# Two half pairs in flight: SyncE gates the last context loads of a perceiver layer on earlier landings

**Profile.** How to read it: one execution, slowest core, us unless ns; L and a number is a source line. 1 busy time by engine, 2 the same in 40 slices (tenths; PEclk the granted TensorE clock), 3 DMA queues, 4 the chain that set the end, 5 groups by cost and what they waited for, 6 DMA issues and landing times.

```text
span 275.5 us, 5379 instructions; the slowest of 8 cores (273.7 to 275.5 us)
## 1 busy us (share of the span) xinstructions
PE 243.5 (88%) x2164; PEld 162.0 (59%) x2164; DVE 104.6 (38%) x318; ACT 82.9 (30%) x225; POOL 31.4 (11%) x101
## 2 busy tenths in 40 slices
PE   0389999998789779879999998999999899999992
PEld 0378556655455546545566655656655589999650
DVE  0622121242133214111433443243141468859752
ACT  1004122121113131111121121122311257776562
POOL 7200000000000000000000001300000195000000
PEclk9999999999999999998999999999999999999998
DMA  6999999999999999999999999999999980000004
GB/s 169 304 331 326 331 333 350 333 328 340 332 339 337 347 323 347 333 335 340 347 333 352 328 343 339 343 333 343 333 339 324 296 256 26 2 2 1 2 1 152
DMA packets 8520, 75.59 MB, mean 274 GB/s; under 512 B 1072, under 2 KB 1328, under 8 KB 3504
## 3 DMA queue, kind: packets, MB, share of 16 engines
q1 hardware_dynamic: 8496, 75.26, 81.9%
HBM read 74.20 MB, written 1.05 MB: 273 GB/s over the span
## 4 chain that ended last, share of the span: by engine, by line
DMA 50%; PE 43%; DVE 2%; ACT 2%; issue 1%; SPq 1%; ACTq 0%
DMA K<-ctx 37%; PE CT_PS L1074 15%; DMA WA<-wa 10%; DMA X<-x 3%; PE S_PS L1304 2%; PE CT_PS L1199 2%; PE S_PS L1099 2%; PE CTX_PS L1138 2%; PE GEN_PS L1304 1%; PE GEN_PS L1160 1%; ACT XN L1022 1%; PE PT_PS L1112 1%; PE CTX_PS L1146 1%; DVE STATS L451 1%; PE C_PS L1104 1%
## 5 line engine op out<-in xcount | busy, mean ns | idle before, releaser
L1074 PE MATMUL CT_PS<-K,KEYW 128*64 128x256 f32 x1024 | 125.3, 387 | 12.9 <-DMA K<-ctx 12.3
L1074 PEld LDWEIGHTS CT_PS<-K,KEYW 128*64 128x64 f32 x1024 | 71.2, 138 | 48.2 <-issue 15.0
L491 DVE TENSOR_REDUCE NEGMAX<-S_PS 128x1 f32<-128x257 f32 x32 | 13.5, 420 | 92.7 <-PE S_PS L1099 92.7
L875 ACT ACTIVATE PR<-S_PS,NEGMAX 128x257 f32<-128x257 f32 x32 | 15.3, 477 | 98.4 <-DVE NEGMAX L491 98.4
L868 ACT COPY CT<-CT_PS 128x256 f32<-128x256 f32 x32 | 12.0, 374 | 48.0 <-PE CT_PS L1074 48.0
L412 POOL COPY PL<-PR 128x1 f32<-128x1 f32 x32 | 5.9, 184 | 179.6 <-DVE PR L501 175.5
L1099 PE MATMUL S_PS<-CT,QB 128*128 128x257 f32 x64 | 21.7, 421 | 0.1
L1099 PEld LDWEIGHTS S_PS<-CT,QB 128*128 128x128 f32 x64 | 9.6, 190 | 9.9 <-issue 9.6
L1138 PE MATMUL CTX_PS<-PT,C 128*64 128x64 f32 x256 | 14.5, 234 | 0.0
L1112 PE MATMUL PT_PS<-CONSTS,PR 128*128 128x128 f32 x64 | 14.0, 300 | 0.0
L1112 PEld LDWEIGHTS PT_PS<-CONSTS,PR 128*128 128x128 f32 x64 | 6.5, 141 | 12.5 <-issue 8.8
(11 more groups left out here) (272 smaller groups left out, 284.6 us busy)
## 6 DMA issues: line engine op xcount, KB each, us to landing
K<-ctx SPq DMA_DIRECT2D x25, 2048.0 KB, 25.8
K<-ctx SPq DMA_DIRECT2D x12, 1024.0 KB, 23.6
K<-ctx SPq DMA_DIRECT2D x4, 512.0 KB, 24.1
X<-x SPq DMA_DIRECT2D x1, 1024.0 KB, 7.4
QUERYW<-queryw SPq DMA_DIRECT2D x1, 1024.0 KB, 10.9
out<-XN SPq DMA_DIRECT2D x4, 256.0 KB, 2.5
WA<-wa SPq DMA_DIRECT2D x1, 784.0 KB, 28.0
TAPB<-taps SPq DMA_DIRECT2D x1, 616.0 KB, 23.0
```

Of the source, the lines that this page charges most:

```text
L491: V.reduce_max(NEGMAX[:, i % 2:i % 2 + 1], S_PS[i % 2][:, 0:NKV], AX.X, negate=True).then_inc(max_made, 1)
L875: A.activation(PR[:, i % 2, :], S_PS[i % 2][:, 0:NKV], ACT.Exp, bias=NEGMAX[:, one], scale=1.0, accum_out=SUMS[:, one]).then_inc(exp_made, 1)
L1074: last = mm(CT_PS[i % 2][c * LKV:(c + 1) * LKV, 0:KMAIN], WKV[:, e, :], K[:, i % SLOTS, e, c, :], start=e == 0, stop=e == EC - 1)
```

**Starting point.**

| | us |
|---|---|
| median of 3 runs (276.83 to 277.4) | 277.23 |
| the profiled execution | 277.27 |
| its span, slowest core (8 cores: 273.7 to 275.5) | 275.5 |
| TensorE busy in the span | 243.5 (88%) |
| its waits for K, 11 of them, the longest 2.0 | 12.3 |
| its wait for WA | 0.6 |

**Task.**

```python
x = x + xattn(layernorm(x), ctx)       # x (64, 32, 1024), ctx (64, 257, 1024)
x = x + hydra_block(layernorm(x))      # down to 128, two two-way state space layers, up to 1024
x = x + lora_experts(layernorm(x))     # 4 experts of rank 16, the best 2

def xattn(Q, K, Wq_d, W_qk, Wkv_d, Wv_u):          # 16 heads, for each of the 64 rows
    C_q, C_kv = Q @ Wq_d, K @ Wkv_d                # (64,32,128), (64,257,64)
    q = (C_q @ W_qk).reshape(64, 32, 16, 64)
    attn = softmax(einsum('bnhl,bkl->bhnk', q, C_kv) / 8)
    V = (C_kv @ Wv_u).reshape(64, 257, 16, 64)
    return einsum('bhnk,bkhd->bnhd', attn, V)
```

**Modification.** From pair 26 on, a load is issued only when an earlier one has landed: each half of pair i waits for the same half of pair i-1, which stands two places ahead in the queue. Of the quarters of pair 31 the first two wait for the first half of pair 30, the last two for its second half. Nothing else changes; the weights behind pair 31 are issued in the same order, with no gate of their own.

```diff
+            def half_landed(i, half):
+
+                return 16 * (i // SLOTS + 1 - (half * WHOLE) // SLOTS)
+
             def load_pair(i):
 
                 wait(sp, ct_filled, i - SLOTS + 1)
...
                 n = EC // pieces
                 for piece in range(pieces):
+                    if i > WHOLE:
+
+                        sp.wait_ge(k_loaded[(i - 1) % SLOTS][piece * PARTS // pieces], half_landed(i - 1, piece * PARTS // pieces))
                     sp.dma_start(K[:, i % SLOTS, piece * n:(piece + 1) * n, :, :], context_rows(i, piece * n, n)).then_inc(loaded[piece], 16)
```

**Effect.** Slower: a run takes 2.0% more time than it did.

| | before | after |
|---|---|---|
| median, us | 277.31 (276.83 to 278.01, 4 runs) | 283.13 (282.86 to 284.39, 4 runs) |
| ratio, 95% interval | | 1.0205 [1.0177, 1.0233] |
| span of the slowest core, us | 275.5 | 281.4 |
| spans of the 8 cores, us | 273.7 to 275.5 | 277.8 to 281.4 |

The change costs 5.8 us (283.13 - 277.31). Ratios here leave disturbed runs out and medians do not, so between runs the ratio is what is compared.

A forecast was written before the change was run, and what follows sets the result against it. The prediction took the DMA queue (337 to 341 GB/s) and TensorE as almost equal limits. With gates adding about 0 and the WA wait gone, 277.2 - 0.6 = 276.6 us, range 275.4 to 279.0.

The forecast's parts named there:

- added cost about 0: At the twelve gates on context loads: 3.1 us of cover less 1.7 us turn-round leaves 1.4 us, so no time added.
- turn-round: At a gate, the time while a half is landed, noticed and replaced; estimated at 1.7 us.
- The slowest DMA engine is never starved: At the gates: 1.4 us is left for DMA engines that run unevenly, so the slowest always has work.
- The other side that I named: At twelve gates: slow engine changes or turn-round above 3.1 us; queue empty 0.2 us each, about 279.5 us; slower given 0.31.
- The gain: Behind the context loads: WA lands near 217, ahead of TensorE at 217.8, so its 0.60 us wait goes.
- start WA together: At WA: gated DMA engines no longer run ahead into later tables, the reading given for 2.0 us of WA's 4.4 us.

**Why the prediction was wrong.**

I forecast 276.6 us, 0.6 faster, with a range to 279.0. The kernel took 283.13 us, ratio 1.0205 [1.0177, 1.0233]: slower, and outside the range.

**The main cause.** With two half pairs in flight, 2 MB, the DMA queue of this kernel can't hold its rate. A gate here is SyncE's wait, before it issues a load of context, for an earlier half pair to land; in the gated stage the slowest core moved 287 GB/s where the same core had moved 336. With the same twelve gates set one place further ahead, so that three halves (3 MB) were in flight, the rate was 327 GB/s on the slowest core and the ratio to before 1.0000 [0.9961, 1.0039]; with four, 1.0004 [0.9974, 1.0034]. TensorE had been busy for 35.99 of the 36 us from 174 to 210, so it had no slack to absorb late context: its waits for it grew from 1.2 to 6.2 us on one core.

**The step that failed** was the price of a gate, "added cost about 0". I took 1.7 us for the turn-round, from a 256 KB store that landed in 2.5 us, set it against the 3.1 us of the half still in flight, and found 1.4 us to spare. The trace after has 7.1 us for two halves whose transfer is 6.2 us, 0.9 us lost for each pair. The store runs at the very end, when the queue is otherwise empty: it priced an idle queue (and a store, where the gates hold loads), and the gates stand where all eight cores load at 279 to 298 GB/s each. The Trainium skill, "DMA: Bandwidth & Descriptors", section "Latency and other measured facts", gives an HBM access latency of 0.2 us on average and 2 us at high load; no run here measured that latency by itself, but the gap between the idle and the loaded price goes the same way.

**"The slowest DMA engine is never starved"** was the other half of that price, and it is open whether it failed too, as the trace doesn't tell the engines apart. A gate opens only when the last of the 16 engines has landed its part of the half, so engines that finish first may run out of work. The Trainium skill says on the same page, section "Why a DMA increments its semaphore by 16 and not by 1", that the engines finish independently and the semaphore counts them; the trace agrees, with 1.5 us between the first and the last engine on a half even under the gates. Add that to the turn-round of 1.7 us and the 3.1 us of cover are already used up. This sum is an argument from the trace, and it explains only 0.1 us of the 0.45 us that a gate cost; a gate that opens before the last engine has landed was not tried.

**A cost that I left out** is the first drain. Some four pairs were in flight before and one may be after, so at the first gate the queue empties before it is refilled. With the gate on pair 31 alone, the last of the 32, the kernel took 278.54 us, 1.3 us more than before (ratio 1.0046 [1.0010, 1.0082], so 0.3 to 2.3 us), and the DMA share, the mean busy share of the 16 DMA engines, was 0.59 for 3 us. With 0.9 us for each of the five pairs that follow, 1.3 + 4.5 = 5.8 us, which is what was measured. So close a match is luck, as the first term alone is 2 us wide; the two were not measured apart in one kernel.

**The other side that I named** was a queue left empty at each gate, 0.2 us each and 279.5 us in all. The direction was right and the mechanism in part: DMA engines did stand idle more (share 0.95 on core 4 and 0.88 on core 6, from 0.99), but busy ones moved less too. The size was wrong: per gate the loss was about 0.45 us.

**Right:** the DMA engines did come closer. The first and the last engine on a half of pair 28 were 5.2 us apart before and 1.5 after on core 4; on core 7, from whose rows I had worked, they were 2.9 and 3.2 us apart before.

**The gain was not there to be had.** I counted 0.60 us for TensorE's wait for WA, the first weights behind the context, because it stood in the chain of core 7. But core 4 had the same span, 275.5 us, and no wait for WA. The reading behind the 0.60 us was off as well. I put the last quarter of the context at 213.9 us, from the median of four quarters, and so WA 4.4 us behind it; on core 7 it landed at 214.9 and WA 3.5 us behind it. Nor did the engines then "start WA together": after the change its first and last engine were still 4.2 us apart on the slowest core, and it landed 3.6 us behind the last quarter, at 224.5 us. With three halves in flight WA was issued 15 us later than before, no wait for it was left on the slowest core, and the ratio was 1.0000. Its interval, 0.4% to either side, would still hide 0.6 us (0.2%); no gain was seen.

**What it was not.** It was not the late issue of the weights: WA was issued at 213 us after the change, at 190 before, but issued at 205.7 us with three halves in flight it cost nothing, and at 207.9 us with pair 31 alone gated 1.3 us in all. It was not the gates as such, since twelve of them on earlier landings cost nothing, and SyncE issued 0.02 us behind each landing. It was not TensorE's clock: core 4 was granted 0.77 of full speed between 204 and 210 us, which of the two levels, 2.4 and 1.2 GHz, is 2.8 of 6 us at the lower one, after it had been idle for 1.2 to 2.0 of each 6 us from 186 to 204. But core 5, granted 0.999 over its whole span, ended 5.7 us later than before (280.8 against 275.1), and core 6 kept 1.00 over 174 to 210 us and ended 5.5 us later (280.9 against 275.4), with its queue at 284 GB/s:

```profile
174.00:210.00 36.00, 31.62 (x280) 19.44 (x278) 10.81 (x34) 9.00 (x26) 4.14 (x13) 1.00 0.88 284
```

**What stays open:** why busy DMA engines moved less. At a share of 0.95, 287 GB/s on core 4 are 302 for a full share, against 339 before (336 at 0.99). So idle engines are under a third of the loss of rate there, and slower packets the rest. On core 6 it is the other way: 284 GB/s at a share of 0.88 are 323 for a full share, and idle engines are most of the loss. On core 4 not every packet slowed: the median 8 KB packet between 174 and 210 us took 309 ns before and after, and the mean rose from 378 to 432 ns, so a part of them took much longer. No run separates whether those wait for their descriptors, for the memory or for the other cores.

**What to carry to other kernels.**

Do not price a limit on what is in flight by a lone transfer at the end of the kernel; here 2 MB were too few and 3 MB enough. The trace shows which it is: with 3 and 4 MB in flight a half took 9.3 and 12.5 us from issue to landing, just what those bytes need at 338 and 336 GB/s, and with 2 MB 7.4 us where its bytes need 6.2. The time under a deep queue doesn't tell how much is needed: the 23.6 us of before, times the rate, are only the 8 MB that were in flight. Leave room for the spread of the 16 engines, and count one drain for the first gate. A wait in the chain of the slowest core is worth only what the next slowest core allows: look whether the other cores have it too.

**What the runs showed of the hardware.**

- A DMA share near 1 is no measure of rate. Core 4, in the changed kernel, has two windows in a row at 1.00 and 0.99 with 249 and 281 GB/s, where it had 336 at 0.99 before:

```profile
174.00:180.00 6.00, 6.00 (x55) 3.43 (x51) 2.74 (x9) 1.30 (x4) 2.37 (x2) 1.00 1.00 249
180.00:186.00 6.00, 5.99 (x55) 3.59 (x51) 1.55 (x5) 1.90 (x5) 0.60 (x4) 1.00 0.99 281
```

- Quarters of 512 KB (4 KB in each partition) in place of halves of 1 MB cost 0.75% [0.47, 1.03] of the kernel with the queue never idle, at 316 GB/s on the slowest core. The Trainium skill, "DMA: Bandwidth & Descriptors", section "Rules for kernel authors", asks for 1 MiB or more in a DMA for the most bandwidth; the trace agrees.
